# A Mamba block with an FP4 feed-forward on eight cores: weights' rounding steps in two parts, and an addition of the tail on another engine

### Which function is being tuned?

```python
def _mamba(x, ...):                                  # x: 16 x 256 x 128, after a layernorm
    x_in, z = split(einsum('bld,ed->ble', x, in_proj_w))      # 256 channels each
    x_in = silu(causal_conv4(x_in) + conv_b)
    delta_in, Bp, Cp = split(einsum('bld,ed->ble', x_in, x_proj_w))   # 256, 16, 16
    delta = softplus(einsum('bld,ed->ble', delta_in, dt_proj_w) + dt_proj_b)
    h = exp(dt * A) * h + dt * B * x                          # per token, channel and state
    y = einsum('bds,bs->bd', h, C) + D * x
    return einsum('ble,de->bld', y * silu(z), out_proj_w)

def fp4_linear(x, w):                                # both sides rounded to FP4 in blocks of 16
    return einsum('bsk,nk->bsn', fp4_quant_dequant(x), fp4_quant_dequant(w))

h = silu(fp4_linear(xn, w_gate)) * fp4_linear(xn, w_up)       # 352 hidden
out = x + _mamba(xn, ...) + fp4_linear(h, w_down)
```

### What does the change do?

The rounding step of the weights is made in two instructions of 560 columns in place of one of 1120, and the first stands ahead of the silu of x_in's second half on ScalarE. GpSimd's limit and addition follow in two parts; its subtraction stays one. In the tail, TensorE's identity product of `prod[:, 0]` is gone: VectorE adds `prod[:, 0]` to `y_ps[0]` for each sequence ahead of its gate, with a wait between the two. The product of the first half's gated y for tiles 2 and 3 moves ahead of the turning of the last y.

```diff
             act.wait_ge(moved_small, 1)
+            act.wait_ge(qw_p, 1)
+            step_of(act, powers[:, 0:WQ // 2], ffn_q[:, 0:WQ // 2]).then_inc(qw_s, 1)
             silu_x(1)
             act.wait_ge(turned_delta, 1)
             act.copy(deltaT[:, :, :].rearrange("p c e -> p (c e)"), dA_ps[0][:, :]).then_inc(moved_deltaT, 1)
-            act.wait_ge(qw_p, 1)
-            step_of(act, powers[:, 0:WQ], ffn_q).then_inc(qw_s, 1)
+            step_of(act, powers[:, WQ // 2:WQ], ffn_q[:, WQ // 2:WQ]).then_inc(qw_s, 1)
             silu_x(0)
...
-            dve.wait_ge(y_joined, 1)
+            dve.wait_ge(last_y_turned, 1)
+            dve.wait_ge(added_p, 1)
             for b in range(SEQS):
-                dve.tensor_tensor(yg[:, 1, seq[b]], y_ps[0][:, seq[b]], silu_z[:, 1, seq[b]], ALU.mult).then_inc(gated, 1)
+                dve.tensor_tensor(prod[:, 1, seq[b]], y_ps[0][:, seq[b]], prod[:, 0, seq[b]], ALU.add).then_inc(y_summed, 1)
+                dve.wait_ge(y_summed, b + 1)
+                dve.tensor_tensor(yg[:, 1, seq[b]], prod[:, 1, seq[b]], silu_z[:, 1, seq[b]], ALU.mult).then_inc(gated, 1)
...
-            pool.wait_ge(qw_s, 1)
-            pool.tensor_scalar(ffn_step, powers[:, 0:WQ], STEP_TOP, ROUND, ALU.min, ALU.max).then_inc(qw_p, 1)
-            pool.wait_ge(qw_p, 2)
-            pool.tensor_tensor(ffn_q, ffn_step, ffn_q, ALU.add).then_inc(qw_p, 1)
-            pool.wait_ge(qw_p, 3)
+            for i in range(2):
+                part = slice(i * (WQ // 2), (i + 1) * (WQ // 2))
+                pool.wait_ge(qw_s, i + 1)
+                pool.tensor_scalar(ffn_step[:, part], powers[:, part], STEP_TOP, ROUND, ALU.min, ALU.max).then_inc(qw_p, 1)
+                pool.wait_ge(qw_p, 2 * i + 2)
+                pool.tensor_tensor(ffn_q[:, part], ffn_step[:, part], ffn_q[:, part], ALU.add).then_inc(qw_p, 1)
+            pool.wait_ge(qw_p, 5)
             pool.wait_ge(u_done[0], 1)
             pool.tensor_tensor(ffn_q, ffn_step, ffn_q, ALU.subtract).then_inc(qw_p, 1)
...
-            def join_y():
-
-                pe.wait_ge(added_p, 1)
-                pe.matmul(y_ps[0][:, :], lhsT=ident[:, :], rhs=prod[:, 0, :], start=True, stop=False, skip_group_check=True)
+            def turn_last_y():
+
                 pe.wait_ge(yT_moved, 2)
                 for o in range(4):
-                    last = pe.matmul(y_last[:, o], lhsT=yT[:, o * P:o * P + P], rhs=ident[:, :], start=False, stop=(o == 3),
+                    last = pe.matmul(y_last[:, o], lhsT=yT[:, o * P:o * P + P], rhs=ident[:, :], start=(o == 0), stop=(o == 3),
                                      skip_group_check=True)
-                last.then_inc(y_joined, 1)
+                last.then_inc(last_y_turned, 1)
...
             sum_states(STEPS - 2)
-            join_y()
             out_mamba(yg[:, 0, :], woT[:, 0, :], (2, 3))
+            turn_last_y()
```

More of the change, by code:

```diff
@@ L217, in mamba_ffn_program @@
         added_p = sem("added_p")
-        y_joined = sem("y_joined")
+        last_y_turned = sem("last_y_turned")
+        y_summed = sem("y_summed")
         c_gated = sem("c_gated")
@@ L754, in _ @@
             last.then_inc(D_ready, 1)
-            pool.wait_ge(qw_s, 1)
-            pool.tensor_scalar(ffn_step, powers[:, 0:WQ], STEP_TOP, ROUND, ALU.min, ALU.max).then_inc(qw_p, 1)
-            pool.wait_ge(qw_p, 2)
-            pool.tensor_tensor(ffn_q, ffn_step, ffn_q, ALU.add).then_inc(qw_p, 1)
-            pool.wait_ge(qw_p, 3)
+            for i in range(2):
[5 more added lines that the diff above has]
+            pool.wait_ge(qw_p, 5)
             pool.wait_ge(u_done[0], 1)
             pool.tensor_tensor(ffn_q, ffn_step, ffn_q, ALU.subtract).then_inc(qw_p, 1)
-            pool.wait_ge(qw_p, 4)
+            pool.wait_ge(qw_p, 6)
             for c0, c1 in ((0, 3 * P), (3 * P, 6 * P), (6 * P, WQ)):
@@ L949, in turn_gate_up @@
             def turn_gate_up(m):
-                pe.wait_ge(qw_p, m + 5)
+                pe.wait_ge(qw_p, m + 7)
                 if m == 1:
@@ L958, in turn_down @@
             def turn_down():
-                pe.wait_ge(qw_p, 7)
+                pe.wait_ge(qw_p, 9)
                 for c, (i0, n) in enumerate(HCHUNKS):
```

### What did one profiled run look like?

One profiled execution on the slowest core, in us unless ns is written; L12 is line 12 of the kernel. 1 busy time (PEld: TensorE's weight loads), 2 busy tenths in 40 slices (PEclk: granted clock), 3 DMA queues, 4 the chain that ended last, 5 costly groups with the idle time before them and its releaser, 6 DMA issues.

```text
span 77.1 us, 1542 instructions; the slowest of 8 cores (76.6 to 77.1 us)
## 1 busy us (share of the span) xinstructions
PE 68.1 (88%) x583; PEld 46.7 (61%) x584; DVE 67.2 (87%) x100; ACT 58.3 (76%) x100; POOL 57.1 (74%) x40
## 2 busy tenths in 40 slices
PE   2999699799999969989996997999997799999940
PEld 2334348324345426678763675889986599996930
DVE  0077999989999999899999999999999999999640
ACT  6009666997599999989839999987999998763000
POOL 5940029189699899999999999999999999360000
PEclk9999999999999999999999999999999999999999
DMA  0789990000145999997997000039500000000003
GB/s 3 224 179 242 365 418 34 0 0 0 38 52 95 308 340 299 261 327 174 325 258 280 29 8 0 0 113 238 195 6 0 0 0 8 0 0 0 0 19 117
DMA packets 5250, 9.56 MB, mean 124 GB/s; under 512 B 1526, under 2 KB 3292, under 8 KB 5116
## 3 DMA queue, kind: packets, MB, share of 16 engines
q1 hardware_dynamic: 4700, 9.46, 41.5%
q10 hardware_dynamic: 544, 0.02, 0.4%
HBM read 8.07 MB, written 1.41 MB: 123 GB/s over the span
## 4 chain that ended last, share of the span: by engine, by line
PE 32%; DVE 30%; ACT 19%; issue 10%; DMA 5%; DVEq 0%
PE turn_ps L820 8%; ACT dA_ps L369 8%; DVE hs L638 8%; ACT hT L376 6%; DVE conv_x L576 5%; DMA x_sb<-in_L_attn_x 5%; PE q_ps L996 4%; PE q_ps L991 3%; PE q_ps L879 3%; PE q_ps L843 3%; PE y_ps L843 2%; DVE q_ps L247 2%; DVE dbx L625 2%; DVE ffn_scale L247 2%; ACT L439 2%
## 5 line engine op out<-in xcount | busy, mean ns | idle before, releaser
L638 DVE TENSOR_TENSOR_SCAN hs<-dA_ps,dbx 128x512 f32<-128x512 f32 x30 | 34.9, 1206 | 0.6 <-ACT dA_ps L369 0.2
L791 POOL TENSOR_TENSOR dbx<-u,b_rows 128x1024 f32<-128x1024 f32 x13 | 30.8, 2404 | 0.1
L369 ACT ACTIVATE dA_ps<-dt,A_col 128x510 f32<-128x510 f32 x30 | 20.7, 700 | 2.0 <-DVE hs L638 1.9
L820 PE MATMUL turn_ps<-ident,hs 128*128 128x128 f32 x112 | 16.0, 285 | 1.2 <-ACT hT L376 1.0
L376 ACT COPY hT<-turn_ps 128x512 f32<-128x512 f32 x28 | 15.3, 597 | 1.4 <-PE turn_ps L820 1.4
L820 PEld LDWEIGHTS turn_ps<-ident,hs 128*128 128x128 f32 x112 | 14.1, 195 | 3.3 <-ACT hT L376 2.3
L248 POOL TENSOR_TENSOR fp_quotients<-fp_values,ffn_scale 128x1120 f32<-128x1120 f32 x1 | 2.1, 2101 | 6.3 <-DVE ffn_scale L246 6.3
L885 PE MATMUL q_ps<-ident 128*128 128x512 f32 x6 | 5.3, 1052 | 1.5 <-POOL ident L736 1.5
L537 DVE BATCH_NORM_STATS2 stats<-x_sb 128x6 f32<-128x128 f32 x4 | 0.9, 281 | 4.4 <-DMA x_sb<-in_L_attn_x 4.4
L879 PE MATMUL q_ps<-xnT,inT 128*128 128x512 f32 x8 | 4.1, 609 | 0.7 <-ACT xnT L394 0.7
L843 PE MATMUL y_ps<-hT,c_diag 128*32 128x128 f32 x128 | 4.4, 278 | 0.2 <-DMA c_diag<-c_diag_dram 0.2
(11 more groups left out here) (151 smaller groups left out, 136.2 us busy)
## 6 DMA issues: line engine op xcount, KB each, us to landing
b_rows<-bc_rows_dram SPq DMA_DIRECT2D x9, 512.0 KB, 7.9
c_diag_dram<-c_diag SPq DMA_DIRECT2D x1, 1024.0 KB, 5.8
c_diag<-c_diag_dram SPq DMA_DIRECT2D x1, 768.0 KB, 5.5
b_rows<-bc_rows_dram SPq DMA_DIRECT2D x2, 256.0 KB, 6.3
x_sb<-in_L_attn_x SPq DMA_DIRECT2D x1, 256.0 KB, 3.6
in_nat<-in_L_attn_in_proj_w SPq DMA_DIRECT2D x1, 256.0 KB, 4.0
dtw_nat<-in_L_attn_dt_proj_w SPq DMA_DIRECT2D x1, 256.0 KB, 4.9
xp_nat<-in_L_attn_x_proj_w SPq DMA_DIRECT2D x1, 256.0 KB, 5.1
```

Source lines behind the costliest of these rows:

```text
L369: act.activation(cols(dA_bank(m)[:, :]), cols(dt[:, half, :]), ACT.Exp, scale=A_col[:, half, s:s + 1]).then_inc(exp_done, 1)
L638: dve.tensor_tensor_scan(out=hs[n % 3][:, TOK * j:TOK * j + TOK], data0=dA_bank(m)[:, :], data1=dbx[n % 3][:, j, :], initial=0.0, op0=ALU. ...
L791: pool.tensor_tensor(dbx[n % 3][:, 2 * p:2 * p + 2, :], u[:, half, :].unsqueeze(1).broadcast_to([P, 2, TOK]), b_rows[:, SG * sg + 2 * p:SG ...
L820: last = pe.transpose(turn_ps[q % 2][:, o * P:o * P + P], cols[:, 4 * q + o, :], ident[:, :])
```

### How fast was the old version?

| what | value |
|---|---|
| time, median of 3 runs | 78.81 us (78.8 to 79.44) |
| the profiled execution: its time, its span | 78.95 us, 77.1 us |
| spans of the cores | 76.6 to 77.1 us |
| granted TensorE clock | 1.0 on seven cores, 0.998 on one |
| busy: PE, VectorE (DVE), ScalarE (ACT), GpSimd (POOL) | 88%, 87%, 76%, 74% |
| ACT copies the last sum (yT), line 457 | 70.00 for 0.59 us, after PE's sum |
| DVE adds the last two products, line 722 | 71.28 for 0.76 us, x2 |
| DVE adds the output to x, line 728 | 73.80 for 0.90 us, x2 |
| POOL's first pass over the weights, line 248 | 11.05 for 2.10 us |
| PE's weight load ahead of the first delta's second half, line 929 | 16.31, after 0.94 us idle, released by ACT's x_in |
| ACT: softplus of the second delta, line 428 | 20.05 for 0.69 us, after 1.13 us idle, released by PE |
| ACT: table load, line 429, and first exponentials, line 369 | 20.76 for 1.28 us, 22.05 for 1.30 us (x2) |
| DVE: first two scans, line 638 | 23.71 for 2.33 us |
| ACT: table load for silu, line 439 | 26.79 for 1.28 us |

### Did it help?

Change in run time: +0.41%.

| | before | after |
|---|---|---|
| time, median of 22 runs each | 78.98 us | 79.23 us |
| ratio of the times | | 1.0041, 95% interval 1.0022 to 1.0059 |
| profiled execution: time, longest span | 78.95, 77.1 us | 79.27, 77.1 us |
| median span of the cores 0 to 3, 4 to 7 | 76.8, 77.0 us | 76.8, 77.0 us |
| time less the longest span, same execution | 1.85 us | 2.17 us |

The change makes the kernel about 0.3 us slower: a ratio 0.0041 above 1 is 0.32 us of 78.98. The interval leaves out 1, and the time lies above the forecast range. The surprise is in the last two rows. In these two executions the spans, which reach from a core's first instruction to its last, did not grow; what grew is the part of the time that lies outside the trace.

What follows compares the result with a forecast made beforehand. The prediction took TensorE to bound the tail, then VectorE after the change. It summed 0.05 us later early and 0.15 us sooner in the tail to 0.1 us gained: 78.7 us, range 78.2 to 79.1 us.

Steps and rivals of the forecast that it cites:

- 0.05 us lost early: Early stage: second softplus 0 to 0.1 us later, with nearly none of u's gain reaching the end; 0.05 us later.
- TensorE's saving, then VectorE's four steps, gains 0.15 us: Tail: the identity product's 1.06 us goes, then VectorE's four dependent 0.42 us steps become the limit; about 0.15 us gained.
- the last sequence's products: End of the tail: output products after VectorE's steps end near 73.6, taking 0.47 us and ending near 74.1.
- u drops to 0.7 us, and nearly none of it reaches the end: Early stage: GpSimd's addition ends near 17.8, so VectorE's u takes 0.7 us, not 1.59; nearly no gain at the end.
- The first scan can start 0.3 to 0.5 us earlier: Early stage, VectorE: with u shorter, the first scan can start 0.3 to 0.5 us earlier.
- The first half step delays x_in by 0.4 us, and the softplus comes 0 to 0.1 us later: Early stage, ScalarE: x_in's second half comes 0.4 us later; TensorE's nearly 0.4 us free leaves the softplus 0 to 0.1 later.
- One alternative that was named beside the forecast: Strongest slower case: delayed x_in pushes TensorE and ScalarE by 0.4 us, VectorE's additions take the tail's gain; 79.2 us.

Runs made afterwards that it cites:

- the change's tail alone: Only the tail of the change, with the weights' steps in one as in the kernel before, against that kernel: 79.12 us, ratio 1.0022.
- the early part alone: Only the weights' steps in two parts, with the tail of the kernel before, against that kernel: 79.11 us against 78.99, ratio 1.0025.

### Why was the prediction wrong?

The prediction said 78.7 us, a gain of 0.1 us, as the sum of 0.05 us lost early and 0.15 us won in the tail. Measured were 79.23 us against 78.98, a ratio of 1.0041 (1.0022 to 1.0059). The gain was taken off 78.81 us, the median of three runs of the kernel before; with 22 runs it is 78.98, so 0.17 us of the distance is the starting point. The rest is the wrong sign.

- **The main cause was in no term of the sum.** The sum was made of what lies between a core's first and last instruction, and put the change of everything else at nothing without a reason. With the change, the time less the longest span rose from 1.80 to 2.09 us, which is 0.29 of the 0.32 us, while the longest span was 77.25 us against 77.18 (means of 20 and 34 runs). What moved it is the length of GpSimd's instruction list, not what the added instructions do. Two clears of one column added to the kernel before raised it from 1.80 to 2.04 us. The whole change with GpSimd's list brought back to its old length, two pairs of other instructions merged, stood at 1.80 us and a ratio of 0.9994 (0.9962 to 1.0025). ScalarE's list made one longer gave 1.79 us, and the change's tail alone 1.78 us. With eight clears in place of two it was 1.79 us again: of 40, 42 and 48 GpSimd instructions on the page, only 42 is dear. What happens outside the trace at that length, and whether at the start or at the end, stays open.

- **The tail: "TensorE's saving, then VectorE's four steps, gains 0.15 us".** The course was right: turning y began 0.64 us after the start of the yT copy, and the last gate ended at 73.55. The term that was mis-sized is the last sequence's products, taken at 0.47 us. That is the step of four passes inside a full stream (2.37 us for twenty). Behind a wait, the four took 0.75 us until VectorE might go on. With both additions ahead of both gates, eight passes behind a wait took 1.22 us, which is again 0.28 us more than their share of the stream (0.95 us). I read the 0.28 us as the first weight load and the last pass's own length, no longer covered by neighbours; no run takes these apart. So the arithmetic from the yT copy to the last addition grew from 4.70 to 4.87 us. With VectorE's two additions left out it took 4.37 us: TensorE's new list by itself saves 0.33 us, and the additions cost 0.50.

- **The tail's loss reaches the end of the span, as far as the spans show.** With the change's tail alone the mean of the cores' spans was 76.88 us against 76.76, about 0.12 us longer (standard errors 0.03 and 0.02), and the time's ratio was 1.0022 (1.0000 to 1.0044). With the early part alone it was 76.70 us, about 0.06 us shorter, which is hardly clear of the scatter. In the whole change the two nearly cancel: 76.78 us.

- **The early part: "u drops to 0.7 us, and nearly none of it reaches the end".** Right: u took 0.71 us in place of 1.59, and the stretch from the silu table load to the yT copy stayed at 43.23 us. The addition of GpSimd that overlapped u had ended at 19.47 and u at 20.01; with the addition over at 17.98 u didn't stretch. The Trainium skill, page "SBUF — State Buffer", section "Who interferes with whom", says that a VectorE instruction with two SBUF inputs contends with a GpSimd instruction that reads SBUF. The trace agrees, by these numbers: u reads dt and x_in, and it ended only 0.54 us after the addition.

- **"The first scan can start 0.3 to 0.5 us earlier" was too much.** It began 0.08 us earlier, counted from u's start. VectorE's next product waited 0.70 us for TensorE's row of B, a wait that u's length had hidden.

- **"The first half step delays x_in by 0.4 us, and the softplus comes 0 to 0.1 us later".** Right in both steps. From VectorE's first convolution step to the silu of x_in's second half it took 2.84 us in place of 2.40, and to the second softplus 9.11 in place of 9.08 (medians of the eight cores). The silu table load then came 6.65 us after the softplus in place of 6.74, as the scan ahead of it was a little earlier.

One alternative that was named beside the forecast gave 79.2 us, close to the 79.23 measured: the delayed x_in would push TensorE and ScalarE by the full 0.4 us, while VectorE's additions took the tail's gain. The number is luck. The additions did take the gain, but of x_in's delay 0.03 us was left at the softplus, and the cost outside the trace stood in no alternative.

Left uncertain is how the parts add up to the last tenth: 0.29 us outside the trace, 0.12 in the tail and 0.06 back from the early part make 0.35 us, and the measured ratio allows 0.17 to 0.47.

### What carries over to other kernels?

When a change of a few tenths of a microsecond can't be found in the trace, subtract the longest span from the time, execution by execution, for both kernels: that difference was steady here (1.75 to 1.87 us in 34 runs of the kernel before), much steadier than the time itself, and it showed a cost that no row shows. Before a small idea is dropped for such a loss, it is worth a run with one or two instructions merged away or padded in on the engine whose list it made longer.

A saving on an engine that ran without gaps must be set against the restart of its stream: here four products behind a wait cost the next engine 0.75 us, not their share of a stream (0.47 us). And the time from the last addition to the end of the span should not be read from one execution: here it varied more than the effect that was looked for. The mean of all cores' spans over all executions told the two apart.

### What did the hardware show that was not expected?

Two one-column clears on GpSimd made the kernel 0.24 us longer outside the trace (2.04 against 1.80 us), and eight of them did not (1.79 us). The Trainium skill, page "Runtime: NRT & Kernel Launch", section "Instruction fetch mechanics", says that each engine's list is fetched in blocks and that crossing a block's boundary is mostly hidden. Whether a boundary plays a part here no run shows: the trace has nothing outside the span.

The end of the span followed the last addition by 2.17 to 2.54 us on the eight cores of one execution of the kernel before. The medians of eight other kernels' executions lay between 2.18 and 2.35 us. How far apart the two stores were doesn't sort them: 0.8 us apart they gave 2.19 to 2.21 us, 0.47 us apart 2.18 to 2.39.
